# Four hand-written engine lists of a graph layer, put in a new order

## The chip, the cores and the metric

The kernel runs on the eight cores of one Trainium2 chip. Each core works on its own eighth of the batch, 16 graphs, and no core waits for another. The metric is the device time of the slowest core, in microseconds (us).

## What is computed

A batch of 128 graphs, each with 128 nodes of 256 features (`x`), and an adjacency matrix for each (`adj`). Four layers follow one another, each as `x = layernorm(x + layer(x, adj))`. Three are masked attention with 4 heads of 64, the fourth is a gated graph layer with 8 heads of 32 (`embs` is `x`, `keep` is 1 where the first entry of a node's row of the mask is off):

```python
# attention layer
sim = einsum('bhid,bhjd->bhij', q, k) * scale
attn = softmax(where(adj, sim, -max), axis=-1)
out = (attn @ v) @ Wo + bo

# graph layer, score_mask = adj
m = embs @ map_w.T + map_b
n = m / max(norm(m per head), 1e-8)
cos_adj = (einsum('bhsd,bhtd->bhst', n, n) * ~sm) > 0.1
q, k = m @ q_w.T + q_b, m @ k_w.T + k_b
p = softmax(where(sm, -1e10, q @ k.T / sqrt(32))) * keep
adj_g = cos_adj * p
out = relu((adj_g @ (embs @ gcn_map_w.T + gcn_map_b)) @ gcn_W.T / (adj_g.sum(-1) + 1))
```

## The kernel before

**Tiling.** A core's 16 graphs are 4 tiles (`t`) of 2 streams (`s`) of 2 graphs (`b`). A pair (t, s) of the graph layer is a *unit* `u` = 0 to 7. The nodes lie on the 128 partitions. An attention *step* `it` = 0 to 11 is one tile of one layer (`LAST` = 11); a step overlaps with the one before it, whose second half (transposed probabilities, weighted values, output projection, residual) is done a step later. Products that need precision are split: a high part (`xt_hi`, `ot_hi`, `w_hi`) is copied out of PSUM by ScalarE, the low part (`xt_lo`, `ot_lo`) is the remainder, which VectorE subtracts, and three products (hi x hi, hi x lo, lo x hi) are added up in PSUM (`split_product`, L532).

**What sets the order.** Nothing schedules this kernel. Each engine has a list written out by hand, and runs it strictly in that order; each helper waits for semaphore counts and then issues its instructions. A helper that waits holds up everything behind it on its engine. Steps 0 to 10 are loops over `attention(it)`. The last step and the graph layer are written out one call after another in a function `graph_layer` for each of four engines: GpSimd (POOL), TensorE (PE), ScalarE (ACT) and VectorE (DVE). The SyncE queue (SP) issues all loads and stores.

**The last attention step**, the calls that matter here:
- ScalarE: `exps(LAST, s, b)` four exponentials with their row sums (L1166). `ot_hi(it, s)` (L1182). `pt1` one half of the transposed probabilities out of PSUM (L1174). `rstd_of(it, s)` the two small operations for 1/sqrt(var) (L1188, L1191), which need `statistics(it, s)`.
- VectorE: `maxima` (L1543) four masked row maxima. `normalise(it, s, b)` takes the reciprocal of the row sums (`rcp`, L1553); for b = 1 it also multiplies the probabilities itself (L1556), for b = 0 GpSimd does (L364). `pt0`, `ot_lo` (L1568), `residual` (L1577, needs the output projection and GpSimd's `x_keep`), `statistics` (L1583, L1587).
- TensorE: `transpose_probs`, `weighted_values` (L682, needs both halves of the transposed probabilities), `project_out` (needs `ot_lo`).
- GpSimd: `normalise` (L364), `norm_rows(it, s)` (L380, L385) writes the layer's normalised rows, `add_bias` (L373) makes `x_keep`.

**A unit of the graph layer**, in its order of dependence: `graph_transpose_x(u)` on TensorE, `graph_xt_hi` / `graph_xt_lo`, `graph_map_value(u, b)` (map and value in one product of 512 columns), `map_value_rows(u, b)` on VectorE (L1684). From there two ways. One makes q and k: `graph_project_q/k`, `graph_q/graph_k` on ScalarE (L1258, L1267). The other makes the normalised rows: `squares` on GpSimd (L416), `head_squares` on VectorE (L1693), `inverse_norms` on ScalarE (L1277, L1279), `normalised` on GpSimd (`norm_cap` L438, `n_rows` L443), `transpose_n` on TensorE, `graph_n` on ScalarE (L1284). Both meet in `job(u, half)`, the scores and the cosines of four heads (L874). Then `job_maxima(u, half, r)` on VectorE (L1709), `graph_exps` on ScalarE (L1297), `job_gates` on VectorE (L1723), `row_fold` on GpSimd (three halvings of the row sums, L427 and L431), `row_sums` on VectorE. `transpose_gates`, `gates_both`, `gated_values`, `out_copy` (L1338) and `transpose_out` bring the gated sum back to rows; `output_scale` (three small operations on `total` and `rcp`, L1740 to L1745), `output_rows` (`scaled`, L1755), `output_sum`, `statistics`, `rstd_of` and `norm_rows` end the unit. `job(u, half)` needs the gates of the job before it. `head_squares(0)` needs `squares(0)`, and that needs both `map_value_rows(0, .)`. In unit 0 and 1 some PSUM banks are still the attention's: `graph_map_value(1, 0)` waits for `residual(LAST, 0)`.

`keep_busy` and `keep_busy_first` (L968) are five products of the identity with itself whose result nobody reads.

Of the kernel before, what the change touches and what calls it, by code (L numbers as in the profile page):

```python
# [33 lines left out]
def build(nc, x, adj, attn_w, attn_bo, gcn_w, gcn_cols, gcn_map_rows, gcn_tail, out):  # L34
# [16 lines left out]
    with ExitStack() as ctx:  # L51
# [179 lines left out]
        ATTN_ITS = LAYERS * NT  # L231
# [108 lines left out]
        def _(pool):  # L340
# [117 lines left out]
            def graph_layer():  # L458
# [19 lines left out]
                norm_rows(LAST, 0)  # L478
# [3 lines left out]
                row_fold(1, 1)  # L482
                norm_rows(LAST, 1)
# [4 lines left out]
                norm_rows(ATTN_ITS, 0)  # L488
# [15 lines left out]
                norm_rows(ATTN_ITS + 1, 0)
# [17 lines left out]
        def _(pe):  # L522
# [467 lines left out]
            def graph_layer():  # L990
# [100 lines left out]
                transpose_n(7)  # L1091
                transpose_gates(6, 0)
# [6 lines left out]
                keep_busy_first(2)  # L1099
                keep_busy(3)  # L1100
# [11 lines left out]
        def _(act):  # L1112
# [242 lines left out]
            def graph_layer():  # L1355

                v_out(LAST, 1)
# [4 lines left out]
                rstd_of(LAST - 2, 0)  # L1362
# [3 lines left out]
                exps(LAST, 0, 1)  # L1366
                ot_hi(LAST - 1, 1)
                exps(LAST, 1, 0)
                inverse_norms(0)
                exps(LAST, 1, 1)  # L1370
                graph_q(0)
                graph_k(0)
                graph_n(0)
                pt1(LAST, 1)
                pt1(LAST, 0)
                rstd_of(LAST - 1, 0)
# [6 lines left out]
                graph_exps(0, 0, 3)  # L1383
                graph_q(1)
# [5 lines left out]
                rstd_of(LAST, 0)  # L1390
# [28 lines left out]
                rstd_of(ATTN_ITS, 0)  # L1419
                inverse_norms(3)  # L1420
                graph_exps(2, 0, 3)
                out_copy(1)
                graph_exps(2, 1, 0)
                graph_exps(2, 1, 1)
                graph_n(3)
# [11 lines left out]
                inverse_norms(4)  # L1437
                out_copy(2)
# [17 lines left out]
                rstd_of(ATTN_ITS, 1)  # L1456
# [28 lines left out]
                out_copy(5)  # L1485
                inverse_norms(7)
                graph_q(7)
# [36 lines left out]
        def _(dve):  # L1524
# [330 lines left out]
            def graph_layer():  # L1855
# [15 lines left out]
                head_squares(0)
                residual(LAST - 1, 0)
                residual(LAST - 1, 1)
                normalise(LAST, 1, 0)
                normalise(LAST, 1, 1)
                statistics(LAST - 1, 0)
# [262 lines left out]
```

How the kernel before makes its waits and increments, by code:

```python
        def wait_x(eng, it, s):  # L260
            if it < NT:
                eng.wait_ge(loaded[it][s], 16)
            else:
                eng.wait_ge(x_done[s], it - NT + FULL)
# [4 lines left out]
            def store_last(b):  # L270
                sp.wait_ge(x_done[1], ATTN_ITS + NT + 1 + b)
                first = graphs(NT - 1, 1).start + b
                sp.dma_start(out[first, :, :], x_rows[:, NT - 1, 1, b]).then_inc(stored[1], 16)
# [10 lines left out]
            def load_bias(layer):  # L285
                for s in range(STREAMS):
                    sp.wait_ge(x_keep_ready[s], layer * NT + FREED)
                sp.dma_start(bias_rows[:], attn_bo[layer]).then_inc(bias_loaded, 16)
# [1 line left out]
            def load_weights(layer):  # L291
                sp.wait_ge(wo_split, layer)
                sp.dma_start(raw_w[:], attn_w[layer].rearrange("m (c p) o -> p m c o", p=P)).then_inc(raw_loaded, 16)
# [1 line left out]
            def load_graph_weights():  # L296
                sp.wait_ge(wo_split, LAYERS)
                sp.dma_start(raw_w[:], gcn_w[0:4].rearrange("m (c p) o -> p m c o", p=P)).then_inc(graph_raw_loaded, 16)
                sp.dma_start(raw_g[:], gcn_w[4].rearrange("(c p) o -> p c o", p=P)).then_inc(graph_raw_loaded, 16)
                sp.dma_start(cols[:], gcn_cols).then_inc(graph_raw_loaded, 16)
                sp.dma_start(row_bias[:, 0], gcn_map_rows).then_inc(graph_raw_loaded, 16)
                sp.wait_ge(const_ready, 3)
                for r in range(P // DK):
```

## Time and profile before

| | us |
|---|---|
| median of 3 runs | 353.37 (352.67 to 376.28) |
| profiled execution, slowest core | 352.7 |
| its span, first to last instruction, core 0 | 350.9 |
| spans of the eight cores | 348.4 to 350.9 |
| PE busy | 322.7 (92%) |
| DVE busy | 269.9 (77%) |
| ACT busy | 250.5 (71%) |
| POOL busy | 173.0 (49%) |

The attention layers fill the span to about 207 us; the stretch to about 247 us is the seam, where the last step and the first two units overlap; units 2 to 7 fill the rest. PE is TensorE, DVE is VectorE, ACT is ScalarE, POOL is GpSimd, SP is SyncE. The shares of busy time are averages over these parts. A row of a timeline gives the start, the length, the engine, the line and the tiles (out<-in), how many instructions it merges, and in brackets how long the engine had been idle and who released it.

### The profile page before, as it was taken

What the parts mean: (1) busy time and instruction counts of PE and PEld (TensorE: products, weight loads), DVE (VectorE), ACT (ScalarE), POOL (GpSimd) and SP (SyncE); (2) the same over time, 40 slices, a digit from 0 to 9 for tenths busy, and PEclk for the clock granted to TensorE, in tenths of its full rate; (3) what the DMA queues carried; (4) which work ended last, traced back from release to release, by engine and by line L of the source; (5) the groups of instructions that cost most, each with busy time, mean ns of one, the idle gap of its engine ahead of it and who ended that gap; (6) DMA issues with size and microseconds to landing.
All of it is one profiled execution on the core that took longest, in us unless ns stands there. A gap on an engine that the chain in (4) does not pass through costs nothing.

```text
span 350.9 us, 10536 instructions; the slowest of 8 cores (348.4 to 350.9 us)
## 1 busy us (share of the span) xinstructions
PE 322.7 (92%) x3778; PEld 285.2 (81%) x3778; DVE 269.9 (77%) x1315; ACT 250.5 (71%) x804; POOL 173.0 (49%) x256
## 2 busy tenths in 40 slices
PE   7999999999999999999999998687989889998683
PEld 6879898989899998989989997676768767777562
DVE  2555888868688888676768758655898999899786
ACT  2486968687777777786777847552769688788863
POOL 0133354555555454444414334551866857778872
PEclk9999999999999999999999999989999999999956
DMA  6840000004000000060000000000000000001012
GB/s 161 243 123 2 2 2 1 3 3 115 22 2 2 4 0 2 2 168 17 2 2 3 0 2 3 1 3 0 4 1 2 2 34 2 3 32 36 29 34 90
DMA packets 11988, 10.13 MB, mean 29 GB/s; under 512 B 2976, under 2 KB 11936, under 8 KB 11936
## 3 DMA queue, kind: packets, MB, share of 16 engines
q1 hardware_dynamic: 11936, 9.46, 9.5%
q8 instruction: 30, 0.49, 0.6%
q14 instruction: 22, 0.18, 0.2%
HBM read 7.36 MB, written 2.10 MB: 27 GB/s over the span
## 4 chain that ended last, share of the span: by engine, by line
PE 72%; DVE 14%; ACT 7%; POOL 2%; issue 2%; DMA 2%; SPq 0%; DVEq 0%
PE psum L532 44%; PE psum L556 8%; PE psum L682 7%; PE psum L645 6%; ACT probs_all L1297 3%; DVE gated_all L1723 3%; DVE probs_all L1709 3%; PE psum L874 3%; DMA raw_w<-in_attn_w 2%; DVE map_value L1684 1%; PE psum L704 1%; ACT kt L1267 1%; ACT probs_t_all L1303 1%; PE psum L968 1%; POOL probs_all L364 1%
## 5 line engine op out<-in xcount | busy, mean ns | idle before, releaser
L1166 ACT ACTIVATE probs_all<-probs_all,neg_max 128x128 f32<-128x128 f32 x192 | 74.4, 391 | 7.5 <-DVE neg_max L1543 7.5
L385 POOL TENSOR_SCALAR x_rows<-y_sum,neg_mean,rstd 128x256 f32<-128x256 f32 x62 | 34.2, 561 | 47.2 <-ACT rstd L1191 43.5
L364 POOL TENSOR_TENSOR probs_all<-probs_all,rcp 128x512 f32<-128x512 f32 x24 | 25.0, 1042 | 57.5 <-DVE rcp L1553 57.4
L1297 ACT ACTIVATE probs_all<-probs_all,neg_max 128x128 f32<-128x128 f32 x120 | 39.2, 393 | 13.0 <-DVE neg_max L1709 12.8
L1543 DVE CUSTOM_DVE_ANT_0 probs_all<-psum,attn_mask 128x128 f32<-128x128 f32 x192 | 41.5, 285 | 1.3 <-PE psum L645 1.3
L373 POOL TENSOR_TENSOR x_keep<-x_rows,bias_rows 128x512 f32<-128x512 f32 x24 | 31.4, 1309 | 21.8 <-DVE y_sum L1577 21.8
L1166 ACT ACTIVATION_READ_ACCUMULATOR probs_all<-probs_all,neg_max 128x1 f32 x192 | 36.5, 190 | 0.0
L1160 ACT ACTIVATE v_rows<-psum 128x512 f32<-128x512 f32 x24 | 14.3, 597 | 27.5 <-PE psum L532 27.5
L1531 DVE TENSOR_TENSOR xt_lo<-psum,xt_hi 128x512 fp32r<-128x512 f32 x24 | 15.7, 687 | 21.2 <-ACT xt_hi L1119 21.2
L1709 DVE CUSTOM_DVE_ANT_0 probs_all<-psum,graph_mask 128x128 f32<-128x128 f32 x120 | 27.9, 285 | 4.3 <-PE psum L874 4.3
L1723 DVE SCALAR_TENSOR_TENSOR gated_all<-psum,probs_all 128x128 f32<-128x128 f32 x120 | 28.5, 286 | 1.6 <-ACT probs_all L1297 1.1
L645 PE MATMUL psum<-kt,qt 64*128 64x128 f32 x384 | 27.1, 280 | 0.0
L1553 DVE RECIPROCAL rcp<-row_sum 128x4 f32<-128x4 f32 x48 | 8.1, 172 | 24.4 <-ACT probs_all L1166 24.4
L682 PE MATMUL psum<-probs_t_all,v_rows 128*64 128x128 f32 x384 | 24.3, 281 | 0.0
L532 PE MATMUL psum<-xt_hi,g_hi 128*128 128x256 f32 (+1 forms) x96 | 24.1, 333 | 0.0
L1583 DVE BATCH_NORM_STATS2 bn<-y_sum 128x6 f32<-128x256 f32 x62 | 23.2, 417 | 0.7
L645 PEld LDWEIGHTS psum<-kt,qt 64*128 64x128 f32 x384 | 23.4, 188 | 0.1
L1556 DVE TENSOR_TENSOR probs_all<-probs_all,rcp 128x512 f32<-128x512 f32 x24 | 22.8, 950 | 0.8
L532 PE MATMUL psum<-xt_hi,w_hi 128*128 128x512 f32 (+1 forms) x72 | 21.9, 385 | 1.1 <-DVE xt_lo L1531 0.5
L532 PE MATMUL psum<-xt_lo,g_hi 128*128 128x256 f32 (+1 forms) x96 | 22.9, 319 | 0.0
L532 PE MATMUL psum<-xt_hi,g_lo 128*128 128x256 f32 (+1 forms) x96 | 22.8, 319 | 0.0
L682 PEld LDWEIGHTS psum<-probs_t_all,v_rows 128*64 128x64 f32 x384 | 21.4, 140 | 1.6 <-issue 0.2
(147 smaller groups left out, 937.4 us busy)
## 6 DMA issues: line engine op xcount, KB each, us to landing
x_rows<-in_x SPq DMA_DIRECT2D x8, 256.0 KB, 5.4
raw_w<-in_attn_w SPq DMA_DIRECT2D x2, 1024.0 KB, 7.5
out<-x_rows SPq DMA_DIRECT2D x7, 256.0 KB, 2.3
raw_w<-in_attn_w SPq DMA_DIRECT2D x4, 256.0 KB, 6.7
raw_w<-in_gcn_w SPq DMA_DIRECT2D x1, 1024.0 KB, 7.4
bias_rows<-in_attn_bo SPq DMA_DIRECT2D x3, 128.0 KB, 3.8
mask_words<-in_adj SPq DMA_DIRECT2D x8, 32.0 KB, 5.3
raw_g<-in_gcn_w SPq DMA_DIRECT2D x1, 256.0 KB, 7.3
```

The lines of the kernel that those rows point to most:

```text
L364: pool.tensor_tensor(probs[s][:, 0], probs[s][:, 0], rcp[s][:, 0:H].unsqueeze(2).to_broadcast([P, H, N]), ALU.mult).then_inc(probs_ready[0 ...
L373: pool.tensor_tensor(x_keep[s][:].rearrange("p (b f) -> p b f", b=GB), x_rows[:, it % NT, s], bias_rows[:].unsqueeze(1).to_broadcast([P, G ...
L385: last = pool.tensor_scalar(x_rows[:, it % NT, s, b], y_sum[s][:, b * D:(b + 1) * D], neg_mean[s][:, b:b + 1], rstd[s][:, b:b + 1], ALU.ad ...
L532: last = pe.matmul(dst, left[a](c), right[b](c), start=(k == 0), stop=(k == n - 1))
L556: return pe.transpose(psum[:, bank + a, o * HP:(o + 1) * HP], rows[half], ident[half, half])
L645: last = pe.matmul(psum[:, score_bank(it, s) + r, o:o + N], qt[s][rows, c, b * N:(b + 1) * N], kt[s][rows, c, b * N:(b + 1) * N], start=Tr ...
L682: last = pe.matmul(psum[r * DH:(r + 1) * DH, WV_BANK[s], o:o + N], v_rows[it % 2][s][:, v:v + DH], probs_t[s][:, r, c * GB + b, :], start= ...
L1166: last = act.activation(probs[s][:, b, h, :], probs[s][:, b, h, :], ACT.Exp, scale=-1.0, bias=neg_max[s][:, b * H + h:b * H + h + 1], accu ...
L1297: act.activation(job_probs[half][:, b, r], job_probs[half][:, b, r], ACT.Exp, scale=-1.0, bias=neg_max[half][:, b * 4 + r:b * 4 + r + 1]). ...
L1543: last = dve.tensor_tensor_reduce(probs[s][:, r, h, :], psum[:, score_bank(it, s) + r, h * N:(h + 1) * N], attn_mask[:, it % NT, s, h % GB ...
L1709: dve.tensor_tensor_reduce(job_probs[half][:, b, r], SCORE[:, r, b * N:(b + 1) * N], graph_mask[:, t, s, b], 1.0, FAR, ALU.add, ALU.min, n ...
L1723: last = dve.scalar_tensor_tensor(gated[half][:, b, r], SCORE[:, r, o:o + N], THRESHOLD, job_probs[half][:, b, r], ALU.is_gt, ALU.mult, ac ...
```

## The change

The change touches the four `graph_layer` lists and nothing else. Each list holds the same calls with the same arguments as before; some stand at another place. No helper, tile, semaphore or DMA is changed. The instruction counts are equal.

On ScalarE, at the seam (the four `x4` groups of L1166 are `exps(LAST, ., .)`, L1182 is `ot_hi(LAST - 1, .)`, L1277 and L1279 are `inverse_norms(0)`, L1258 to L1284 are q, k and n of unit 0). Before:

```order
L1166 ACTIVATE probs_all,row_sum<-probs_all,neg_max 128x128 x4
L1182 ACTIVATE ot_hi<-psum 128x512
L1166 ACTIVATE probs_all,row_sum<-probs_all,neg_max 128x128 x4
L1182 ACTIVATE ot_hi<-psum 128x512
L1166 ACTIVATE probs_all,row_sum<-probs_all,neg_max 128x128 x4
L1277 ACTIVATE log_sq<-head_sq,floor_col 128x16
L1279 ACTIVATE inv_norm<-log_sq 128x16
L1166 ACTIVATE probs_all,row_sum<-probs_all,neg_max 128x128 x4
L1258 ACTIVATE qt<-psum,fused_b 128x256 x2
L1267 ACTIVATE kt<-psum,fused_b 128x256 x2
L1284 ACTIVATE m_rows<-psum 128x2x4x64
```

And now:

```order
L1166 ACTIVATE probs_all,row_sum<-probs_all,neg_max 128x128 x4
L1182 ACTIVATE ot_hi<-psum 128x512 x2
L1166 ACTIVATE probs_all,row_sum<-probs_all,neg_max 128x128 x12
L1277 ACTIVATE log_sq<-head_sq,floor_col 128x16
L1279 ACTIVATE inv_norm<-log_sq 128x16
L1188 ACTIVATE log_var<-mean_var,eps_col 128x2
L1191 ACTIVATE rstd<-log_var 128x2
L1258 ACTIVATE qt<-psum,fused_b 128x256 x2
L1284 ACTIVATE m_rows<-psum 128x2x4x64
L1174 ACTIVATE probs_t_all<-psum 128x8x64
L1267 ACTIVATE kt<-psum,fused_b 128x256 x2
L1174 ACTIVATE probs_t_all<-psum 128x8x64
```

Both `ot_hi` moved ahead of the second group, `inverse_norms(0)` behind the last, and the copies of k and n changed places.

On VectorE, at the same place, behind the last maxima of the attention (L1684 is `map_value_rows(0, .)`, L1568 `ot_lo(LAST - 1, .)`, L1553 and L1556 `normalise(LAST, ., .)`). Before:

```order
L1684 TENSOR_TENSOR map_value<-psum,row_bias 128x512 x2
L1568 TENSOR_TENSOR ot_lo<-psum,ot_hi 128x512 x2
L1553 RECIPROCAL rcp<-row_sum 128x4 x2
L1556 TENSOR_TENSOR probs_all<-probs_all,rcp 128x512
L1693 TENSOR_REDUCE head_sq<-square 128x16
L1577 TENSOR_TENSOR y_sum<-psum,x_keep 128x512 x2
L1553 RECIPROCAL rcp<-row_sum 128x4 x2
L1556 TENSOR_TENSOR probs_all<-probs_all,rcp 128x512
```

And now:

```order
L1553 RECIPROCAL rcp<-row_sum 128x4
L1568 TENSOR_TENSOR ot_lo<-psum,ot_hi 128x512
L1684 TENSOR_TENSOR map_value<-psum,row_bias 128x512
L1568 TENSOR_TENSOR ot_lo<-psum,ot_hi 128x512
L1684 TENSOR_TENSOR map_value<-psum,row_bias 128x512
L1553 RECIPROCAL rcp<-row_sum 128x4
L1577 TENSOR_TENSOR y_sum<-psum,x_keep 128x512
L1693 TENSOR_REDUCE head_sq<-square 128x16
L1583 BN_STATS bn<-y_sum 128x6 x2
L1587 BN_AGGR mean_var<-bn 128x2 x2
L1577 TENSOR_TENSOR y_sum<-psum,x_keep 128x512
```

The first reciprocal and the first `ot_lo` went to the front, the other `ot_lo` between the two `map_value_rows`, and both multiplications behind `head_sq`.

On TensorE, behind the transposes of the last step's probabilities (L874 is `job(0, 0)`, L682 `weighted_values(LAST, .)`):

```order
 L556 MATMUL psum<-ident,probs_all 128x64 x32
-L874 MATMUL psum<-kt,qt 128x128 x8
-L874 MATMUL psum<-m_rows 128x128 x8
-L682 MATMUL psum<-probs_t_all,v_rows_1 64x128 x8
-L682 MATMUL psum<-probs_t_all,v_rows_0 64x128 x8
+L682 MATMUL psum<-probs_t_all,v_rows_1 64x128 x8
+L682 MATMUL psum<-probs_t_all,v_rows_0 64x128 x8
+L874 MATMUL psum<-kt,qt 128x128 x8
+L874 MATMUL psum<-m_rows 128x128 x8
 L532 MATMUL psum<-w_hi,ot_hi 128x256 x2
```

The first job of the graph layer now follows both weighted values.

The diff, cut to the pieces of the seam, of units 1 to 3 and of the tail:

```diff
# GpSimd
                 add_bias(LAST, 1, LAYERS - 1)
+                row_fold(0, 0)
                 squares(1)
                 normalised(1)
-                row_fold(0, 0)
+                norm_rows(LAST, 0)
                 row_fold(0, 1)
...
                 row_fold(1, 1)
+                norm_rows(ATTN_ITS, 0)
                 norm_rows(LAST, 1)
# TensorE
                 transpose_n(7)
+                keep_busy_first(2)
+                keep_busy(3)
                 transpose_gates(6, 0)
...
                 transpose_gates(7, 0)
-                keep_busy_first(2)
-                keep_busy(3)
                 transpose_last_gates(0)
# ScalarE
                 graph_exps(1, 0, 2)
-                graph_exps(1, 0, 3)
                 graph_q(2)
                 graph_k(2)
+                graph_exps(1, 0, 3)
                 out_copy(0)
...
                 gates_both(1, 1)
                 graph_xt_hi(4)
+                inverse_norms(3)
                 graph_exps(2, 0, 0)
# VectorE
                 job_gates(0, 0, 0)
+                residual(LAST, 0)
                 job_gates(0, 0, 1)
                 job_gates(0, 0, 2)
                 job_gates(0, 0, 3)
-                residual(LAST, 0)
-                residual(LAST, 1)
                 statistics(LAST, 0)
                 map_value_rows(1, 0)
+                row_sums(0, 0)
+                residual(LAST, 1)
                 map_value_rows(1, 1)
+                statistics(LAST, 1)
                 head_squares(1)
...
                 map_value_rows(3, 1)
-                statistics(LAST, 1)
                 job_gates(1, 1, 1)
...
+                statistics(ATTN_ITS + 2, 0)
                 job_maxima(7, 0, 0)
```

## Rows read from the trace of the kernel before

**Rows 1.** Cores: us from first to last instruction, mean granted TensorE clock.

```profile
core 0: 350.9 us, clock 0.976
```

**Rows 2.** Windows, core 0: us, busy PE PEld DVE ACT POOL, PE clock, DMA.

```profile
228.00:229.00 1.00, 1.00 (x22) 1.00 (x25) 0.57 (x1) 0.97 (x4) 0.00 (x0) 0.50 0.05 16
270.00:280.00 10.00, 8.87 (x105) 7.20 (x96) 9.62 (x59) 6.44 (x23) 6.49 (x10) 1.00 0.01 2
335.00:336.00 1.00, 1.00 (x28) 1.00 (x20) 0.88 (x5) 0.50 (x2) 0.84 (x3) 0.50 0.00 0
```

**Rows 3.** Chain that ended last, seam and beyond: start us, us, what.

```profile
211.12 1.90 PE psum L682 x32
213.02 2.99 PE psum L532 x12
...
216.73 1.20 DVE ot_lo L1568 x2
218.09 1.04 POOL probs_all L364
219.13 1.46 POOL square L416
...
227.87 1.99 PE psum L874 x32
229.86 2.64 PE psum L682 x32
...
235.32 0.20 DVE probs_all L1709
...
237.97 5.88 PE psum L532 x36
...
246.64 1.66 PE psum L532 x6
...
258.47 1.17 PE psum L874 x32
```

**Rows 4.** Timeline of PE, its stops: start, us, what, [idle before <-releaser].

```profile
217.38 0.50 PE L532 MATMUL psum<-w_hi,ot_hi 128*128 128x256 f32 x2 [1.38 <-DVE ot_lo L1568]
...
225.92 0.46 PE L556 MATMUL psum<-ident,n_rows 64*128 64x64 f32 x8 [2.58 <-POOL n_rows L443]
...
233.90 0.50 PE L532 MATMUL psum<-w_hi,ot_hi 128*128 128x256 f32 x2 [1.43 <-DVE ot_lo L1568]
```

**Rows 5.** Timeline of ACT (ScalarE) at the seam.

```profile
213.53 0.58 ACT L1182 ACTIVATE ot_hi<-psum 128x512 fp32r<-128x512 f32 x1
...
215.55 0.58 ACT L1182 ACTIVATE ot_hi<-psum 128x512 fp32r<-128x512 f32 x1
...
221.33 0.31 ACT L1277 ACTIVATE log_sq<-head_sq,floor_col 128x16 f32<-128x16 f32 x1 [3.66 <-DVE head_sq L1693]
```

**Rows 6.** Timeline of DVE (VectorE) at the seam.

```profile
220.61 0.69 DVE L1693 TENSOR_REDUCE head_sq<-square 128x16 f32<-128x512 f32 x1 [0.93 <-POOL square L416]
```

**Rows 7.** Timeline of POOL (GpSimd) at the seam.

```profile
224.58 1.19 POOL L443 TENSOR_TENSOR n_rows<-map_value,norm_cap 128x256 f32<-128x256 f32 x2
```

**Rows 8.** Tile `total`, in every unit: ns min/median/max, first and last start.

```profile
L1740 DVE TENSOR_TENSOR total<-gate_sum,row_sum x8: 144/248/912, 256.3 to 344.1; 128x16 f32<-128x16 f32 x8
...
L1745 DVE TENSOR_TENSOR total<-rcp,keep x8: 174/232/903, 257.5 to 344.6; 128x16 f32<-128x16 f32 x8
```

**Rows 9.** Timelines of PE and then ACT in the tail.

```profile
327.93 0.71 PE L556 MATMUL psum<-ident,gated_all 64*128 64x64 f32 x16 [1.30 <-ACT m_rows L1284]
...
334.21 1.24 PE L874 MATMUL psum<-kt,qt 32*128 32x128 f32 x16 [1.06 <-DVE gated_all L1723]
...
339.18 2.50 PE L968 MATMUL psum<-ident 128*128 128x128 f32 x10
341.61 1.12 PE L556 MATMUL psum<-ident,probs_all 64*128 64x64 f32 x16
...
339.90 1.00 ACT L1303 ACTIVATE probs_t_all<-psum 128x1024 f32<-128x1024 f32 x1
```

More of the change, by code:

```diff
@@ L492, in graph_layer @@
                 output_sum(2)
+                norm_rows(ATTN_ITS, 1)
                 squares(5)
@@ L495, in graph_layer @@
                 normalised(5)
+                norm_rows(ATTN_ITS + 1, 0)
                 row_fold(4, 0)
@@ L502, in graph_layer @@
                 row_fold(5, 0)
+                output_sum(4)
                 row_fold(5, 1)
-                norm_rows(ATTN_ITS + 1, 0)
                 squares(7)
@@ L1355, in graph_layer @@
             def graph_layer():
+                rstd_of(LAST - 2, 0)
                 v_out(LAST, 1)
@@ L1365, in graph_layer @@
                 ot_hi(LAST - 1, 0)
-                exps(LAST, 0, 1)
                 ot_hi(LAST - 1, 1)
                 exps(LAST, 1, 0)
+                exps(LAST, 0, 1)
+                exps(LAST, 1, 1)
                 inverse_norms(0)
-                exps(LAST, 1, 1)
+                rstd_of(LAST - 1, 0)
                 graph_q(0)
-                graph_k(0)
                 graph_n(0)
                 pt1(LAST, 1)
+                graph_k(0)
                 pt1(LAST, 0)
-                rstd_of(LAST - 1, 0)
                 rstd_of(LAST - 1, 1)
@@ L1383, in graph_layer @@
                 graph_exps(0, 0, 3)
+                rstd_of(LAST, 0)
                 graph_q(1)
@@ L1389, in graph_layer @@
                 graph_exps(0, 1, 1)
-                rstd_of(LAST, 0)
+                rstd_of(LAST, 1)
                 graph_exps(0, 1, 2)
@@ L1418, in graph_layer @@
                 graph_exps(2, 0, 2)
-                rstd_of(ATTN_ITS, 0)
-                inverse_norms(3)
                 graph_exps(2, 0, 3)
                 out_copy(1)
+                graph_n(3)
                 graph_exps(2, 1, 0)
                 graph_exps(2, 1, 1)
-                graph_n(3)
                 graph_exps(2, 1, 2)
@@ L1485, in graph_layer @@
                 out_copy(5)
+                graph_q(7)
                 inverse_norms(7)
-                graph_q(7)
                 graph_exps(6, 1, 0)
@@ L1864, in graph_layer @@
                 maxima(LAST, 1, 1)
+                normalise(LAST, 0, 0)
+                ot_lo(LAST - 1, 0)
                 map_value_rows(0, 0)
+                ot_lo(LAST - 1, 1)
                 map_value_rows(0, 1)
-                ot_lo(LAST - 1, 0)
-                ot_lo(LAST - 1, 1)
-                normalise(LAST, 0, 0)
-                normalise(LAST, 0, 1)
[L1871 to L1876, printed above, removed]
+                normalise(LAST, 1, 0)
+                residual(LAST - 1, 0)
+                head_squares(0)
+                statistics(LAST - 1, 0)
+                residual(LAST - 1, 1)
+                normalise(LAST, 1, 1)
+                normalise(LAST, 0, 1)
                 statistics(LAST - 1, 1)
@@ L1909, in graph_layer @@
                 job_gates(1, 0, 0)
-                row_sums(0, 0)
                 job_maxima(1, 0, 2)
@@ L1933, in graph_layer @@
                 row_sums(1, 0)
+                row_sums(1, 1)
                 head_squares(3)
@@ L1936, in graph_layer @@
                 job_maxima(2, 0, 1)
-                row_sums(1, 1)
                 graph_xt_lo(4)
@@ L1942, in graph_layer @@
                 job_gates(2, 0, 1)
-                map_value_rows(4, 0)
                 job_gates(2, 0, 2)
@@ L1946, in graph_layer @@
                 output_scale(1)
+                map_value_rows(4, 0)
                 output_rows(1)
@@ L1991, in graph_layer @@
                 job_gates(4, 0, 2)
+                row_sums(3, 1)
                 job_gates(4, 0, 3)
-                row_sums(3, 1)
                 output_scale(3)
@@ L2062, in graph_layer @@
                 job_gates(7, 0, 3)
-                statistics(ATTN_ITS + 2, 0)
                 output_scale(6)
```

19 lines of the change are left out of this document (7 added, 12 removed).

## The prediction

> **What bounds the kernel now.** I read the cores first: core 0 is the slowest, 350.9 us at a granted clock of 0.976 [rows 1]. Its profiled execution took 352.7 us, so 1.8 us lie around the span. Then the windows: deep in the graph layer (270 to 280 us) TensorE is busy 8.87 of 10 us and VectorE 9.62 [rows 2]. There neither engine alone sets the end; the chain goes back and forth between them, and what is late there is late by little. So I looked ahead of it, at the seam, where the last attention step and graph unit 0 overlap (about 211 to 247 us). There the chain of waits [rows 3] steps through all four engines, and TensorE stands still three times: 1.38 us for `ot_lo`, 2.58 us for `n_rows`, 1.43 us for `ot_lo` [rows 4]. These waits are the room there is.
>
> The 2.58 us wait is a circle of list positions, not of work. ScalarE has `inverse_norms(0)` ahead of its last group of four exponentials and stands 3.66 us in front of it [rows 5]. It needs `head_sq`, VectorE waited 0.93 us for GpSimd's `square` [rows 6], and `square` came late because `normalise` on GpSimd needed `rcp`, which stood on VectorE behind both `ot_lo`, the second of which waited for an `ot_hi` that ScalarE had behind two groups of exponentials.
>
> **The change, step by step.** No instruction is added or removed; all is order. I walk the new lists with the durations of the old rows, up to the start of `graph_map_value(2, 0)`, which stands at 246.64 [rows 3].
>
> (a) *First stop.* Both `ot_hi` now follow one group of exponentials. In the old row a group and an `ot_hi` take 2.02 us together (213.53 to 215.55), so a group takes about 1.5 [rows 5]. `ot_hi(., 0)` ends at 214.11 as before, and `ot_lo(., 0)`, put ahead of both `map_value_rows` on VectorE, needs 0.6 of the 1.20 us that two take [rows 3]. VectorE is free of its maxima at 214.5, so it is done at about 215.2. TensorE is through with the map at 213.02 + 2.99 = 216.01 [rows 3] and goes on at once instead of at 217.38. Gain 1.37.
>
> (b) *Second stop.* TensorE's next piece (two output projections, q and k) took from 217.38 to 225.92 less 2.58, that is 5.96 us [rows 4]; now it ends at 216.01 + 5.96 = 221.97. `n_rows(0)` must be ready by then. `map_value_rows(0, 1)` is done at about 217.05, since VectorE squeezes one `ot_lo` between. `square` takes 1.46 us in its row, which I take as the long end [rows 3], and 1.04 as the GpSimd product ahead of it, which is as wide [rows 3]: ready at 218.1 to 218.5, `head_sq` 0.69 later. ScalarE ends its three groups at 214.49 + 3 x 1.54 = 219.11 and is no longer held by `inverse_norms(0)`, which follows them. With 0.55 us for it, 0.3 for `norm_cap` and 1.19 for `n_rows` [rows 7], the rows are there at 221.2. One VectorE multiplication may come between the two `n_rows` halves and hold GpSimd up; it is as wide as an `ot_lo`, 0.6, so the late end is 221.8. Either end is ahead of 221.97. The stop falls away; 225.92 becomes 222.0, 3.9 in all.
>
> (c) *Third stop.* Before, `job(0, 0)` stood ahead of both `weighted_values(LAST)`: 1.99 and 2.64 us, and then 1.43 us of waiting [rows 3, 4]. Now the weighted values come first and the job lies over `ot_hi` and `ot_lo`. TensorE: transposes to 223.9, held up by `graph_n(0)`; values of stream 1 from 223.95, 0.95 us (half of 1.90 [rows 3]); stream 0, whose `pt1` waits for `graph_k(0)`, from 224.95 to 225.9; job to 227.1 (1.17 at full clock [rows 3]). Second `ot_lo` ready at 227.2, `project_out(LAST, 0)` at 227.25 instead of 233.90: 6.65 in all. This takes the clock to stay full. In the old row it stood at 0.50 in 228 to 229 us [rows 2], after the 2.58 us stop and a stretch mostly of transposes; with the stop gone, I take it to stay.
>
> (d) *Residual.* VectorE did eight maxima and eight gates ahead of `residual(LAST, 0)`, and TensorE's next product waited from 233.90 to 237.97, 4.07 us [rows 4, 3]. Now it stands behind two gates: VectorE 227.3 + 1.7 (eight maxima of 0.2 [rows 3]) + 0.4 (two gates, as long) + 0.6 = 230.0, TensorE's own two projections 227.25 + 2.95 = 230.2. Gain 1.1 more, 7.8 in all. `row_sums(0, 0)` now stands ahead of `residual(LAST, 1)` and needs `row_fold(0, 0)`, which GpSimd finishes at about 232.6, before VectorE gets there at 232.9. So the wait that this adds costs nothing; if the fold were late, `map_value_rows(1, 1)` and k of unit 1 would be late with it, 1 for 1.
>
> (e) *To unit 2.* q and k of unit 1, kt, transposes, xt took 8.67 us (237.97 to 246.64 [rows 3]); by the walk 8.4. Gain 0.2: **8.0** at unit 2.
>
> (f) *Units 1 to 3.* Everything after 246.64 takes its place 8.0 earlier. In unit 1 `graph_exps(1, 0, 3)` now follows `graph_q(2)` and `graph_k(2)`, so `row_fold(1, 0)` starts about 1.3 us later and no longer lies on `output_scale(0)`. The two additions of that step took 912 and 903 ns at most and 144 and 174 at least [rows 8]. The 912 are unit 0's, 0.77 too much; with a smaller part of the second addition I put the overlap at 1.0 us, on the chain into `job(1, 1)`. `statistics(LAST, 1)` leaves this stretch, and `inverse_norms(3)` comes ahead of exponentials. I count 0.3 for these, up to unit 3. Between 0 (a new overlap instead of the old) and 1.3, I take **1.3**, since the order that removes the overlap can be followed.
>
> (g) *Tail.* The five idle products stood between the last gate transposes, 339.18 to 341.61 [rows 9], and now lie behind `transpose_n(7)`, in a gap of 1.30 us where TensorE waits for `graph_n(7)` [rows 9]. At full clock half of 2.50 is 1.25: they fit. `transpose_last_gates(0)` then waits for ScalarE's copy, 339.90 + 1.00 = 340.9, instead of 341.61: **0.7**. The stores leave SP's queue in the same order; the earlier `norm_rows` let them go earlier, and the last one still follows the last row.
>
> Sum: 8.0 + 1.3 + 0.7 = 10.0. From 352.7 that is 342.7; the runs' median is 353.37, 0.7 above the profiled execution, so **343.4**.
>
> **A rule weighed.** The windows show the clock at half (0.50) in 335 to 336 us too, with job(7, 1) at 334.21 in 1.24 us per 16 against 1.17 for 32 at full clock [rows 2, 9, 3]. By rows alone the tail's products stay at half either way. The Trainium skill, "TensorE: Matmul & The Clock Gate", section "What's actually happening", says that the full clock is released by activity and that a quiet engine falls back to half. By it the idle products' new place could save the clock, or their leaving the tail could hold it down to the end. The next part works out both from rows.
>
> **Rivals.**
> 1. *The tail keeps its clock.* The idle products fill the 1.3 us gap ahead of the fall. Then `job(7, 1)` is 0.9 shorter, the last transposes and values together 0.9: 341.6. Against it: TensorE still has other gaps there, the 1.06 ahead of `job(7, 1)` among them [rows 9]. The opposite, the half clock to the last product, costs 0.3 at most, as little follows.
> 2. *The lead is partly given back.* VectorE is busy 9.62 of 10, and its small additions are blocked whenever a GpSimd fold runs beside them: 912 and 903 ns at worst, 248 and 232 in the median [rows 8]. So six of eight `output_scale` ran nearly free. If GpSimd's new times lay a fold on each of these six at 1.05 us, 6.3 would be lost, and with (f) not gained the time is 351.0. For it: all folds move. Against it: most lists keep their order behind unit 3.
> 3. *The change doesn't do this*: a seam wait takes the old one's place. The likeliest is `head_squares(0)`, which stands ahead of both multiplications on VectorE: if `square` is late by x, the last probabilities are too. Half of the 8.0 back gives 347.4.
> 4. *Slower.* The clock falls in mid-layer. TensorE is busy 8.87 of 10 there, so each microsecond at half costs about half of one. It decides from 20 us at half more than before (10.0 back); at 35 us it gives 343.4 + 17.5 = 361. For it: it fell at the seam after one stop of 2.58 us. Against it: no stop of that length remains, and a stop of 1.30 at 327.93 [rows 9] did not bring it down by itself.
>
> **Numbers.** The forecast case (all within 342 to 345.5) 0.55; rival 1 0.13; rival 2 0.14; rival 3 0.14; rival 4 0.04. The range 341 to 349 leaves out the far halves of rivals 2 and 4. A measurement of this kernel tells about 2% from no change, that is 346.3 and 360.4. Faster by over 2%: the first two cases and a part of rivals 2 and 3, 0.75. Within 2%: 0.22. Slower: 0.03.
>
> **What would show it.** In the changed profile `n_rows` ends before TensorE gets to its transposes, and no `n_rows` wait stands there (b); `weighted_values` at 0.95 us each, clock 1.00 from 220 to 240 (c); the products of `map_value(1, 0)` begin at about 230 (d), of unit 2 at 238.6 (e); the first `total` takes 0.15 us and not 0.91 (f); no idle product ahead of the last transposes (g). The prediction is wrong if unit 2 begins later than 241, or if it begins at 238.6 and the end is less than 7 us earlier.

## The result, and the profile after

The changed kernel took 343.07 us in the median of four runs (342.16 to 343.86). Against the kernel before, run beside it, the ratio is 0.9717 with a 95% interval of 0.9671 to 0.9764; of 353.37 us that is 10.0 us less. (In some runs several cores are slowed down and the time is 369 us or more; such runs are left out here and below, two of the kernel before among them.) The forecast was 343.4.

The profiled execution took 343.37 us, against 352.7. From the page of the changed kernel, which shows its slowest core (`PEclk` is TensorE's granted clock in 40 equal slices of the span, 9 for 90% or more):

```profile
span 341.6 us, 10536 instructions; the slowest of 8 cores (339.6 to 341.6 us)
PEclk9999999999999999999999999999999999999976
```

The view of the cores, against [rows 1]:

```profile
core 0: 339.7 us, clock 0.983
...
core 5: 341.6 us, clock 0.985
```

Another core is the slowest now: core 0, the slowest before, lost 11.2 us of its span, while the slowest core's span fell by 9.3.

The rest is read on core 0, as before. Windows (columns as in [rows 2]):

```profile
224.00:225.00 1.00, 1.00 (x20) 0.83 (x20) 0.30 (x1) 0.67 (x3) 0.77 (x3) 1.00 0.00 0
228.00:229.00 1.00, 1.00 (x11) 1.00 (x10) 1.00 (x9) 1.00 (x5) 0.00 (x0) 1.00 0.00 0
270.00:280.00 10.00, 8.90 (x157) 7.03 (x155) 9.63 (x64) 8.94 (x26) 5.24 (x8) 1.00 0.01 3
335.00:336.00 1.00, 0.00 (x0) 0.00 (x0) 1.00 (x5) 0.13 (x1) 0.00 (x0) 0.50 0.60 216
```

The clock is full at the seam, where it stood at 0.50 in [rows 2]. In the middle of the graph layer TensorE and VectorE are as busy as before (8.90 and 9.63 of 10, against 8.87 and 9.62). At the very end the clock is still at 0.50.

The chain of waits at the seam, to be laid beside [rows 3]:

```profile
212.65 0.96 ACT ot_hi L1182 x2
213.61 4.63 ACT probs_all L1166 x24
...
219.13 1.65 POOL n_rows L443 x2
...
222.89 2.08 PE psum L682 x32
225.00 0.61 ACT ot_hi L1182
225.62 0.70 DVE ot_lo L1568
226.37 8.99 PE psum L532 x60
```

The timeline of TensorE, against [rows 4], and at its end the tail, against [rows 9]:

```profile
220.92 0.46 PE L556 MATMUL psum<-ident,n_rows 64*128 64x64 f32 x8 [0.20 <-POOL n_rows L443]
...
222.89 2.06 PE L682 MATMUL psum<-probs_t_all,v_rows 128*64 128x128 f32 x32
...
226.37 0.51 PE L532 MATMUL psum<-w_hi,ot_hi 128*128 128x256 f32 x2 [0.31 <-DVE ot_lo L1568]
...
238.15 0.73 PE L532 MATMUL psum<-g_hi,xt_hi 128*128 128x512 f32 x2 [0.32 <-DVE xt_lo L1674]
...
316.31 1.38 PE L968 MATMUL psum<-ident 128*128 128x128 f32 x10
...
323.69 0.73 PE L874 MATMUL psum<-kt,qt 32*128 32x128 f32 x16 [1.05 <-DVE gated_all L1723]
...
329.92 1.12 PE L556 MATMUL psum<-ident,probs_all 64*128 64x64 f32 x16 [2.27 <-ACT probs_t_all L1303]
331.18 1.93 PE L937 MATMUL psum<-probs_t_all,map_value 128*32 128x128 f32 x32
```

The stop for `n_rows` went from 2.58 to 0.20 us, the one for `ot_lo` from 1.43 to 0.31, and the first from 1.38 to nothing. The same places on ScalarE and GpSimd, against [rows 5] and [rows 7]:

```profile
218.14 0.30 ACT L1277 ACTIVATE log_sq<-head_sq,floor_col 128x16 f32<-128x16 f32 x1
```

```profile
219.13 1.64 POOL L443 TENSOR_TENSOR n_rows<-map_value,norm_cap 128x256 f32<-128x256 f32 x2
```

On VectorE `head_sq` ([rows 6]), the first two additions ([rows 8]), and the scaling of the outputs of units 0 and 6 (L1755), which serve as marks below:

```profile
217.12 0.69 DVE L1693 TENSOR_REDUCE head_sq<-square 128x16 f32<-128x512 f32 x1
...
247.79 0.17 DVE L1740 TENSOR_TENSOR total<-gate_sum,row_sum 128x16 f32<-128x16 f32 x1
248.27 0.18 DVE L1745 TENSOR_TENSOR total<-rcp,keep 128x16 f32<-128x16 f32 x1
...
250.97 0.69 DVE L1755 SCALAR_TENSOR_TENSOR scaled<-psum,total 128x512 f32<-128x512 f32 x1
...
326.20 0.68 DVE L1755 SCALAR_TENSOR_TENSOR scaled<-psum,total 128x512 f32<-128x512 f32 x1
```

**Where the time went.** Counted from the first product of `graph_map_value(0, 0)` (212.95 before, 211.97 after, core 0), since the cores come to it up to 1.7 us apart. `job(u, half)` is the start of its first product on TensorE, whose list is the same before and after from `job(0, 1)` to unit 6:

| mark, core 0 | before | after | earlier |
|---|---|---|---|
| `project_out(LAST - 1, 1)` after the first stop | 4.43 | 2.89 | 1.54 |
| `transpose_n(0)` | 12.97 | 8.95 | 4.02 |
| `project_out(LAST, 0)` | 20.95 | 14.40 | 6.55 |
| `graph_map_value(1, 0)` | 25.02 | 17.47 | 7.55 |
| `graph_map_value(2, 0)` | 33.69 | 26.18 | 7.51 |
| L1755 of unit 0 | 47.32 | 39.00 | 8.32 |
| L1755 of unit 1 | 62.89 | 54.30 | 8.59 |
| `job(2, 0)` | 54.93 | 46.59 | 8.34 |
| `job(3, 0)` | 67.84 | 59.10 | 8.74 |
| L1755 of unit 2 | 75.95 | 67.42 | 8.53 |
| `job(4, 0)` | 79.81 | 70.90 | 8.91 |
| L1755 of unit 3 | 88.28 | 79.03 | 9.25 |
| `job(5, 0)` | 91.92 | 82.66 | 9.26 |
| L1755 of unit 5 | 112.48 | 103.21 | 9.27 |
| L1755 of unit 6 | 124.44 | 114.23 | 10.21 |

Three quarters of the gain is there by unit 2, at the seam. A further 0.8 comes at unit 0's outputs, and 0.9 between the marks of units 5 and 6. Between units 2 and 3 the marks of L1755 show 0.7 more, but 0.4 of it is no gain: `output_rows(2)` itself stands one call of `job_maxima` later in VectorE's new list (L1755 starts 1.01 us after L1745 and not 0.60). TensorE's marks, which nothing displaces, show a lead that grows by 0.2 to 0.4 from one to the next, 0.9 in all from `job(2, 0)` to `job(5, 0)`.

### The profile page after: what moved, and what is told of

Same layout as the page of the kernel before. It is cut to its first block, busy times and chain, and to the rows that moved or that the text cites. A ratio compares the mean times of both kernels' runs of the same rounds, so it can differ in the third digit from the quotient of the medians.

```text
span 341.6 us, 10536 instructions; the slowest of 8 cores (339.6 to 341.6 us)
## 1 busy us (share of the span) xinstructions
PE 319.2 (93%) x3778; PEld 283.2 (83%) x3778; DVE 268.7 (79%) x1315; ACT 251.0 (73%) x804; POOL 172.5 (51%) x256
## 4 chain that ended last, share of the span: by engine, by line
PE 70%; ACT 11%; DVE 11%; DMA 2%; issue 2%; POOL 2%; SPq 1%; DVEq 0%; POOLq 0%
PE psum L532 44%; PE psum L556 8%; PE psum L682 6%; PE psum L645 6%; ACT probs_all L1297 3%; DVE probs_all L1709 3%; DMA x_rows<-in_x 2%; ACT probs_all L1166 2%; DVE gated_all L1723 2%; PE psum L874 2%; ACT probs_t_all L1303 1%; PE psum L704 1%; ACT probs_all L1309 1%; ACT kt L1267 1%; DVE xt_lo L1674 1%
## 5 line engine op out<-in xcount | busy, mean ns | idle before, releaser
L1166 ACT ACTIVATE probs_all<-probs_all,neg_max 128x128 f32<-128x128 f32 x192 | 74.4, 390 | 7.9 <-DVE neg_max L1543 7.9
L1166 ACT ACTIVATION_READ_ACCUMULATOR probs_all<-probs_all,neg_max 128x1 f32 x192 | 36.2, 188 | 0.0
L1553 DVE RECIPROCAL rcp<-row_sum 128x4 f32<-128x4 f32 x48 | 8.2, 173 | 23.7 <-ACT probs_all L1166 23.6
L427 POOL TENSOR_TENSOR fold<-probs_all 128x512 f32<-128x512 f32 x15 | 19.2, 1280 | 11.2 <-ACT probs_all L1297 11.2
L682 PE MATMUL psum<-probs_t_all,v_rows 128*64 128x128 f32 x384 | 23.7, 276 | 0.0
L1556 DVE TENSOR_TENSOR probs_all<-probs_all,rcp 128x512 f32<-128x512 f32 x24 | 22.2, 925 | 0.8
```

Of the source, the lines that this page charges most:

```text
L682: last = pe.matmul(psum[r * DH:(r + 1) * DH, WV_BANK[s], o:o + N], v_rows[it % 2][s][:, v:v + DH], probs_t[s][:, r, c * GB + b, :], start= ...
L1166: last = act.activation(probs[s][:, b, h, :], probs[s][:, b, h, :], ACT.Exp, scale=-1.0, bias=neg_max[s][:, b * H + h:b * H + h + 1], accu ...
```

## Experiments

**The two halves of the change.** The first kernel takes the new order of the seam alone, up to the start of unit 2 on each list; the second keeps the seam of before and takes all the rest. A piece of the first:

```diff
                 transpose_probs(LAST, 0)
-                job(0, 0)
                 weighted_values(LAST, 1)
                 weighted_values(LAST, 0)
+                job(0, 0)
                 project_out(LAST, 0, LAYERS - 1)
```

> The kernel before, with the new order only up to the start of unit 2 (ScalarE to graph_xt_hi(2), VectorE to graph_xt_lo(2), TensorE to graph_transpose_x(2), GpSimd to normalised(1)); behind that the old order. Theory (the lead of the seam is carried to the end): about 7.5 us faster than before, that is near 345.5, with VectorE's scaled rows of unit 0 about 7.5 us earlier than before. Rival (the old order behind the seam loses or the new one makes most of the gain): under 4 us faster.

> The opposite: the old order up to the start of unit 2, the new one behind it (rstd_of(LAST, 1) stays at its old place, as its statistics do). Theory: 1 us at unit 1, 0.7 more behind unit 3, about 1 in the tail, so 2 to 3 us faster than before, near 350.5. Rival (the parts only work together): no change.

The seam alone: 344.57 us, ratio 0.9781 (0.9747 to 0.9814), L1755 of unit 0 at 39.79 on core 0. The rest alone: 349.78 us, ratio 0.9933 (0.9911 to 0.9956), with L1755 of unit 0 at 46.44 and the clock still falling between 225 and 231 us on all eight cores. The product of the ratios is 0.9715, the whole change's is 0.9717: the halves add. What the lead gains from `job(2, 0)` to `job(5, 0)` is in the second half: 0.9 with the rest alone, nothing with the seam alone.

**What the clock costs at the seam.** The order of before, with nine idle products put into the 2.58 us stop:

```diff
                 graph_project_k(0)
+                keep_busy(9)
                 transpose_n(0)
```

> The kernel before, with nine more idle products on TensorE behind graph_project_k(0), in the stop of 2.58 us where it waits for n_rows. They compute nothing that is read. Theory (a part of the seam's gain is the clock, which fell on seven of eight cores after that stop): the clock stays at 1.00 through 220 to 240 us and the kernel is about 1.6 us faster, though it has more to do. Rival (the clock falls for another reason, or the half clock was hidden): same time or up to 0.3 slower, clock 0.50 around 228.

```profile
222.46 2.17 PE L968 MATMUL psum<-ident 128*128 128x128 f32 x18
...
225.19 0.46 PE L556 MATMUL psum<-ident,n_rows 64*128 64x64 f32 x8 [0.56 <-POOL n_rows L443]
...
228.18 1.97 PE L682 MATMUL psum<-probs_t_all,v_rows 128*64 128x128 f32 x32
```

That is TensorE's timeline on core 7. The products fill the stop, 0.56 of it is left, and the clock stays at 1.00 through the seam on all cores: both weighted values take 1.97 us together, against 2.64 in [rows 3]. The windows of the same core:

```profile
226.00:227.00 1.00, 0.72 (x22) 0.61 (x17) 0.69 (x1) 0.80 (x2) 0.00 (x0) 1.00 0.00 0
...
228.00:229.00 1.00, 1.00 (x28) 0.88 (x22) 0.00 (x0) 0.59 (x3) 0.70 (x2) 1.00 0.00 0
```

L1755 of unit 0 came at 45.7 on every core. In the kernel before it came at 46.8 to 47.3 on the seven cores whose clock fell, and at 45.71 on core 2, whose clock did not. So the fall cost up to 1.6 us, and of core 0's 8.3 the new order of work itself is 6.7. (Both parts stand in the walk of (c), which goes from products at half clock to products at full clock.) The run took 350.43 us, ratio 0.9966 (0.9944 to 0.9988); the mean span over the cores was 347.8 us, 1.5 below that of the kernel before beside it (349.3).

**TensorE's list or the circle.** One kernel swaps only `job(0, 0)` behind the weighted values (the piece shown above). The other takes only ScalarE's and VectorE's order up to the last probabilities:

```diff
# ScalarE
                 ot_hi(LAST - 1, 0)
-                exps(LAST, 0, 1)
                 ot_hi(LAST - 1, 1)
                 exps(LAST, 1, 0)
-                inverse_norms(0)
+                exps(LAST, 0, 1)
                 exps(LAST, 1, 1)
+                inverse_norms(0)
# VectorE
-                map_value_rows(0, 0)
-                map_value_rows(0, 1)
+                normalise(LAST, 0, 0)
                 ot_lo(LAST - 1, 0)
+                map_value_rows(0, 0)
                 ot_lo(LAST - 1, 1)
```

> The kernel before, with only job(0, 0) moved behind both weighted_values(LAST) on TensorE. Theory (this hides ot_hi and ot_lo under the job): the stop of 1.43 us ahead of project_out(LAST, 0) shrinks to 0.3 or less, 1 to 2 us faster. Rival (project_out was held up by VectorE's maxima and residual behind it): the stop moves to the wait for the residual, 0 to 0.5 us.

> The kernel before, with the circle of the seam undone on two engines alone: on ScalarE both ot_hi(LAST - 1) ahead and inverse_norms(0) behind the exponentials, on VectorE the new order up to statistics(LAST - 1, 1). TensorE keeps job(0, 0) ahead of the weighted values, the residual stays behind eight gates. Theory (terms a and b of the prediction, plus the clock that stays full): the stop of 2.58 us for n_rows is 0.3 or less, no half clock at the seam, 5 to 6 us faster than before (near 346.7), about 2 us slower than the new seam. Rival (the wait only moves to the next stop): under 3 us faster, and the stop ahead of project_out(LAST, 0) is over 2 us.

TensorE's timeline with the swap alone, core 3:

```profile
226.85 0.46 PE L556 MATMUL psum<-ident,n_rows 64*128 64x64 f32 x8 [2.58 <-POOL n_rows L443]
...
228.73 3.44 PE L682 MATMUL psum<-probs_t_all,v_rows 128*64 128x128 f32 x32
...
233.59 0.51 PE L532 MATMUL psum<-w_hi,ot_hi 128*128 128x256 f32 x2 [0.17 <-DVE ot_lo L1568]
...
238.07 0.70 PE L532 MATMUL psum<-g_hi,xt_hi 128*128 128x512 f32 x2 [1.37 <-DVE y_sum L1577]
```

and with the circle's two lists alone, core 0:

```profile
220.61 0.46 PE L556 MATMUL psum<-ident,n_rows 64*128 64x64 f32 x8 [0.17 <-POOL n_rows L443]
...
227.08 0.50 PE L532 MATMUL psum<-w_hi,ot_hi 128*128 128x256 f32 x2 [1.43 <-DVE ot_lo L1568]
...
231.15 0.70 PE L532 MATMUL psum<-g_hi,xt_hi 128*128 128x512 f32 x2 [0.96 <-DVE y_sum L1577]
```

The swap alone gave 351.75 us, ratio 0.9980 (0.9962 to 0.9998), about 0.7 us, nearer to its rival than to its theory. It removes its stop (0.17 for 1.43), but the next product then waits 1.37 for `y_sum`, and the values run at half clock (3.44 us) since the 2.58 us stop is still ahead of them. On its two cores whose clock did not fall it brought unit 0 0.8 earlier (44.91 against 45.71). The circle alone gave 346.56 us, ratio 0.9848 (0.9822 to 0.9875), 5.3 us: the `n_rows` stop is gone, no core's clock falls at the seam, and L1755 of unit 0 comes at 41.82, 5.5 earlier. The stops for the second `ot_lo` (1.43) and for `y_sum` (0.96) are still there; these fall to the rest of the new seam. So the greater part of the seam's gain is the circle, as read in [rows 5, 6]. TensorE's swap pays little by itself; what it pays once the circle is undone no run separates from the new place of `residual` and the rest, which with it bring unit 0 a further 2.0 (39.79 against 41.82).

**The fold beside the additions.** The changed kernel with one step put back:

```diff
                 graph_exps(1, 0, 2)
+                graph_exps(1, 0, 3)
                 graph_q(2)
                 graph_k(2)
-                graph_exps(1, 0, 3)
```

> The changed kernel, with graph_exps(1, 0, 3) back at its old place, ahead of graph_q(2) and graph_k(2). Theory (then row_fold(1, 0) lies on output_scale(0) again): the first two additions on total take 0.9 and 0.5 us, not 0.14 and 0.17, and the kernel is 0.7 to 1.0 us slower than the changed one, near 344. Rival (the overlap costs nothing on the chain): 0.2 or less.

VectorE's timeline and then GpSimd's, core 0:

```profile
248.05 0.91 DVE L1740 TENSOR_TENSOR total<-gate_sum,row_sum 128x16 f32<-128x16 f32 x1
...
249.28 0.48 DVE L1745 TENSOR_TENSOR total<-rcp,keep 128x16 f32<-128x16 f32 x1
```

```profile
247.65 1.27 POOL L427 TENSOR_TENSOR fold<-probs_all 128x512 f32<-128x512 f32 x1 [1.94 <-ACT probs_all L1297]
```

The fold, 128x512 elements, runs from 247.65 to 248.92, and the addition issued at 248.05 ends with it, after 0.91 us instead of 0.17. The Trainium skill, "SBUF — State Buffer", section "Who interferes with whom", says that a VectorE instruction with two SBUF inputs contends with a GpSimd instruction that reads SBUF; the trace agrees. L1755 of unit 0 moved by 0.72 (39.72 for 39.00), and the run took 343.18, ratio 0.9753 (0.9731 to 0.9776). The price holds. The ratio alone does not tell it from the changed kernel's; the mark does.

**The growth of the lead from unit 2 on.** The sums `row_sums(3, 1)` of unit 3 stand elsewhere on VectorE now. The changed kernel with `row_sums(3, 1)` back behind the last gate of unit 4's first half, run beside the changed kernel itself:

```diff
-                row_sums(3, 1)
                 job_gates(4, 0, 3)
+                row_sums(3, 1)
                 output_scale(3)
```

> The changed kernel, with row_sums(3, 1) back behind job_gates(4, 0, 3). Theory (the 0.7 us that the changed kernel gains between the scaled rows of units 2 and 3 come from this one operation, which now fills VectorE's wait for the exponentials): that stretch is 12.3 us again and not 11.6, and the kernel is 0.4 to 0.7 us slower than the changed one. Rival (the gain comes from ScalarE's or GpSimd's new order there): the stretch stays at 11.6 to 11.8, same time.

> The changed kernel itself, as the measure for the other three of this call. Expected at 0.972 of the kernel before, as measured first.

Unit 2 to 3 took 11.80 us, not 12.3, and unit 3 to 4 took 12.54 instead of 12.64: net about 0.1. The changed kernel took 342.48 (ratio 0.9731, 0.9705 to 0.9757), this one 343.06 (0.9737, 0.9710 to 0.9764). The theory fell. It had taken the whole 0.7 for a gain, while 0.4 of it is the displaced mark. On TensorE's marks the lead still grows by 0.8 from `job(2, 0)` to `job(5, 0)` here, as against 0.9. Which calls bring that stays open, beyond their lying in the order behind the seam.

**The tail.** First the idle products moved back to their old place, in an otherwise changed kernel, in two runs:

```diff
                 transpose_n(7)
-                keep_busy_first(2)
-                keep_busy(3)
                 transpose_gates(6, 0)
...
                 transpose_gates(7, 0)
+                keep_busy_first(2)
+                keep_busy(3)
                 transpose_last_gates(0)
```

> The changed kernel, with the five idle products back ahead of transpose_last_gates(0). Theory of the prediction (term g): 0.7 us slower, from the products on the path alone. Rival (at their new place they also keep the clock up): the clock falls at 318 to 325 us on most cores and not at 328, job(7, 1) then takes 2.1 us and not 1.2, and the slowest core is 1.2 us slower or more.

> The same kernel as e8_idle_back, beside the changed kernel on one chip. By the first run, the idle products cost nothing at the old place, since they fit at full clock into the stop of 2.3 us ahead of the last transposes and keep the clock up there: same time as the changed kernel within 0.5 us, or up to 0.5 faster. The prediction's term of 0.7 us says: 0.7 slower.

342.06 us, ratio 0.9724 (0.9703 to 0.9746), and 343.52 us, ratio 0.9751 (0.9725 to 0.9777). Only the second has the changed kernel beside it (342.48, ratio 0.9731). By the ratios it is 0.7 us slower, but the two intervals overlap. TensorE on core 1 of the second:

```profile
328.09 1.38 PE L968 MATMUL psum<-ident 128*128 128x128 f32 x10
...
330.43 0.71 PE L556 MATMUL psum<-ident,probs_all 64*128 64x64 f32 x16 [0.96 <-ACT probs_t_all L1303]
```

At full clock the ten products take 1.38 us and TensorE still waits 0.96 for ScalarE's copy behind them: there they delay nothing. On five cores of the first of these runs the clock fell at 319 to 328 us, and on three it held to 334. So what the old place costs or brings hangs on when the clock falls, and the slowest core, which the metric takes, shows no clear difference. The eight cores together do. From L1755 of unit 6 to the last instruction:

| us, profiled execution | least | most | mean of 8 cores |
|---|---|---|---|
| kernel before | 12.5 | 13.5 | 13.0 |
| changed kernel, first comparison | 13.4 | 13.9 | 13.6 |
| changed kernel, beside the second run | 13.4 | 13.9 | 13.5 |
| idle products moved back, first run | 12.5 | 13.5 | 12.8 |
| idle products moved back, second run | 12.5 | 13.5 | 12.9 |

In the stretch ahead, from the mark of unit 5 to that of unit 6, the new place is 0.1 to 0.2 shorter in the mean (11.2 against 11.3 and 11.4). So in these executions the new place of the idle products costs 0.4 to 0.7 us in the mean of the cores. In all fast runs of the second comparison the mean span is 339.9 us with them moved back and 340.2 with them at the new place.

Then four fills more, in the gaps behind `transpose_gates(6, 1)`, `gated_values(6)`, `transpose_out(6)` and `transpose_gates(7, 0)`, with the five left where the change has them:

```diff
                 transpose_gates(6, 1)
+                keep_busy(4)
                 gated_values(6)
+                keep_busy(3)
                 job(7, 1)
                 transpose_out(6)
+                keep_busy(4)
                 transpose_gates(7, 0)
+                keep_busy(7)
                 transpose_last_gates(0)
```

> The changed kernel, with 4, 3, 4 and 7 more idle products in the tail's stops on TensorE (behind transpose_gates(6, 1), gated_values(6), transpose_out(6) and transpose_gates(7, 0)). Theory (the clock falls in the tail because TensorE stands still there): the clock stays at 1.00 on all cores up to the last products, the last transposes and values take 0.7 and 1.1 us, not 1.1 and 1.9, and the slowest core is 1 to 1.5 us faster than the changed kernel, near 341.8. Rival (the stops are shorter than the filling or the fall does not come from them): same or slower.

> The same kernel as e7_tail_fill, beside the changed kernel on one chip. Theory (a full clock in the tail shortens the last transposes and values and takes job(7, 1) at half clock off the slowest cores): 1 to 1.5 us faster than the changed kernel, ratio to the kernel before 0.968 to 0.970. Rival (the difference between the first runs was one of chips): 0.3 or less.

```profile
327.64 1.83 PE L968 MATMUL psum<-ident 128*128 128x128 f32 x14
...
329.97 0.71 PE L556 MATMUL psum<-ident,probs_all 64*128 64x64 f32 x16 [0.51 <-ACT probs_t_all L1307]
331.00 1.08 PE L937 MATMUL psum<-probs_t_all,map_value 128*32 128x128 f32 x32 [0.32 <-DVE probs_t_all L1784]
```

That is TensorE on core 0 of the second run. The last values take 1.08 us instead of 1.93. The two runs gave 340.82 us, ratio 0.9696 (0.9671 to 0.9720), and 341.84 us, ratio 0.9703 (0.9677 to 0.9729). From L1755 of unit 6 to the last instruction it is 12.6 us in the mean of the cores, and no core takes over 12.8. In the second run, each of five runs (341.28 to 342.01) is below each of the changed kernel beside it (342.27 to 343.81), and the mean span over the cores is 339.1 us for 340.2. This is the best version found: 1.1 us below the changed kernel in the mean of the runs and of the cores (0.6 in the medians), and about 10.2 below the kernel before in that comparison. The clock held to 334 us or longer on all cores in the first run.

## Why the prediction came out as it did

The seam, (a) to (d), came nearly as walked. The step that failed is (g), the tail: its 0.7 did not reach the end, and moving the idle products costs time in the mean of the cores. (e) was too high by 0.2, (f) too low by 0.4, and 0.9 between the marks of units 5 and 6, most of it a clock that the forecast had only in a rival, filled the gap.

- **(a), first stop: right.** 1.54 for 1.37; the stop is gone and the first new product starts at once.
- **(b), second stop: right, by little.** 4.02 for 3.9. `n_rows` took 1.65 us and not 1.19, with two VectorE multiplications beside it where the walk had one; the late end of the walk was 221.8, and the rows were there at 220.78, which is 221.8 once the 0.98 of the earlier start is added. A stop of 0.20 is left. The circle's two lists do this alone.
- **(c), third stop: right, the clock included.** 6.55 for 6.65. The weighted values take 2.08 for both (walked: 0.95 each), and the clock stays full. That the clock stays stood there as a condition; it was worth 1.6 of the 8.3 at unit 0.
- **(d), residual: right, 0.25 short.** 7.55 for 7.8.
- **(e), to unit 2: wrong in its term.** 0.2 more was counted; 0.04 less came. TensorE needed 8.71 us from `map_value(1, 0)` to `map_value(2, 0)`, as against 8.67 before, where the walk had 8.4. In the trace TensorE runs into a wait of 0.32 for `xt_lo`, which the walk had put at nothing and which is about the 0.3 that it was short; before, the same wait stood there with 0.31.
- **(f), up to unit 3: 1.3 counted, 1.74 came.** Of it 0.8 is there at L1755 of unit 0 and 1.1 at unit 1; the fold beside `total` is 0.72 of that, where the step had 1.0. The rest, 0.3, was to come from `statistics` and `inverse_norms(3)`. On TensorE's marks the lead grows by 0.9 from `job(2, 0)` to `job(5, 0)`, and no run shows which of the moved calls bring it.
- **(g), the tail: wrong, and this is the step that failed.** The step said that `transpose_last_gates(0)` waits for ScalarE's copy and that this is 0.7 on the path. It does wait for the copy (2.27 us stop), and from L1755 of unit 6 to these transposes it is now 3.72 us instead of 4.22, 0.5 less. But nothing of it reaches the end: from the same mark to the last rows written (L1822) it takes 10.82 us, before 10.80. The chain of before and of after shows what ate it. Before:

```profile
342.87 1.57 PE psum L937 x32
344.45 0.46 PE psum L948 x2
```

  After:

```profile
331.18 1.93 PE psum L937 x32
333.11 0.63 PE psum L948 x2
```

  Behind the idle products of before the clock came back in the middle of the last values (1.57 us) and the first output transposes ran at full speed (0.46). Without them both ran at half, 0.36 and 0.17 longer. The prediction had put this case, the half clock to the last product, at "0.3 at most"; it was 0.5 on core 0, which is all of the gain. On five other cores it was more: there the clock had held, or had come back sooner, and the stretch from the mark of unit 6 to the last instruction is now 0.8 to 1.1 us longer (13.6 in the mean of all eight, 13.0 before). What the step took for a cost on the path, products that end at 341.61 behind a copy that ends at 340.9, holds at half clock; where the clock was full they ended 0.96 ahead of the awaited tile and cost nothing.
- **What was not counted.** `job(7, 1)` ran at full clock (0.73 us for x16 against 1.24 in [rows 9]) on six of eight cores, and from the mark of unit 5 to that of unit 6 it took 11.02 us instead of 11.96. Cores 4 and 7, which had the full clock there before too, took 11.29 before and 11.02 after, so 0.7 of the 0.9 is the clock and 0.3 the order. This looks like the first half of rival 1, which had put it at 0.9, without its second half: the clock fell behind `job(7, 1)`, in the 2.27 us stop, and not ahead of it. That the idle products' new place did it is not shown: with them moved back, five and three of eight cores took 11.0 too, as against six and five in the changed kernel. The two runs with four more fills show the second half. They gave 1.1 us, where the rival had 0.9.
- **The sum.** 10.0 was forecast and 10.0 measured, and an agreement this close is luck: by the marks of core 0, (a) to (e) together and (g) brought 1.2 less than counted (0.5 and 0.7), (f) and the stretch of `job(7, 1)` 1.4 more (0.4 and 0.9).
- **Rival 2** came in one place. Of the additions that had run nearly free, unit 6's now lies on a fold, since `statistics(ATTN_ITS + 2, 0)` no longer stands ahead of it on VectorE. Before, and then after:

```profile
335.02 0.14 DVE L1740 TENSOR_TENSOR total<-gate_sum,row_sum 128x16 f32<-128x16 f32 x1
```

```profile
323.55 1.08 DVE L1740 TENSOR_TENSOR total<-gate_sum,row_sum 128x16 f32<-128x16 f32 x1
```

  and beside it on GpSimd:

```profile
323.33 1.27 POOL L427 TENSOR_TENSOR fold<-probs_all 128x512 f32<-128x512 f32 x1 [1.37 <-ACT probs_all L1297]
```

  The chain of the changed kernel runs through this addition. What it costs no run shows. Unit 1's additions stay slow as well, 1.02 and 0.48 us now and 0.47 and 0.90 before.
- **Rivals 3 and 4** did not come. The marks never fall back by more than 0.1 between two units, `head_sq` came 2.5 us earlier counted from the same first product, and the clock is 1.00 in mid-layer.

## What to carry to other kernels

Where several engines wait in turn, follow the chain backwards through the lists until an instruction turns up that stands ahead of work ready before it; undoing that position can pay for more than the wait that showed it, while a reordering of the engine that waits paid little by itself (5.3 against 0.7 us here). A stop of TensorE is worth more than its length if the clock falls behind it, and a few idle products in a stop that can't be removed cost nothing here where they ended before the awaited tile; look at the granted clock behind each place from which such products are taken away, and on every core, since the slowest core alone hides it. Read the steps of a change at marks along the span, since a sum can come out right on steps that cancel, and take for marks instructions that the change has not moved within their list.

## What the runs showed of the hardware that was not expected

- The clock falls at different places for one program. In the changed kernel it fell at 323 to 325 us on cores 1 and 5 and at 328 to 329 on the other six; at the seam of before it fell on seven of eight cores and on core 2 it did not. The Trainium skill, "TensorE: Matmul & The Clock Gate", section "What's actually happening", calls the measuring of activity free-running, so that the point at which the clock changes depends on how it lies to the program's products. The trace agrees in that the same instructions kept the clock on one core and lost it on another; on which side a core comes out could not be forecast here. It makes 0.7 us between cores at the mark of unit 6 (11.7 against 11.0 from that of unit 5), and up to 1.6 at the seam.
- An addition of 128x16 elements, 0.17 us alone, took 0.91 beside a fold, and up to 1.08 in unit 6 of the changed kernel: five to six times its length. The whole chain moved by 0.72 for the one in unit 0.
- GpSimd was held up in turn: two halves of `n_rows` took 1.64 us in the changed kernel and 1.19 before, with two VectorE multiplications of 128x512 beside them.
